# The 7x7 deformable stage: weighting the transposed source on GpSimd, preparing the next x on ScalarE

**Trace summary.** One profiled execution on the slowest core, in us unless ns is written; L12 is line 12 of the kernel. 1 busy time (PEld: TensorE's weight loads), 2 busy tenths in 40 slices (PEclk: granted clock), 3 DMA queues, 4 the chain that ended last, 5 costly groups with the idle time before them and its releaser, 6 DMA issues. The chain is left out here.

```text
span 6010.9 us, 116422 instructions
## 1 busy us (share of the span) xinstructions
PE 5372.6 (89%) x44140; PEld 3740.3 (62%) x44140; DVE 4679.6 (78%) x10427; ACT 3537.6 (59%) x4799; POOL 704.6 (12%) x848
## 2 busy tenths in 40 slices
PE   5999999999996898899988999889999996999798
PEld 2545545555442566777667775677756885555698
DVE  5988888888885699878898788987889995434333
ACT  2767767767772576556676566756667883211242
POOL 2111111111101102101121011030110000000000
PEclk9999999999998999999999999999999998999898
DMA  4212211211212454224643245532355333111798
GB/s 153 62 46 65 63 57 53 69 52 51 71 39 80 119 138 106 66 62 101 157 110 76 63 102 127 131 77 64 85 131 140 82 85 108 42 43 42 188 238 199
DMA packets 198318, 562.40 MB, mean 94 GB/s; under 512 B 64454, under 2 KB 78974, under 8 KB 167344
## 3 DMA queue, kind: packets, MB, share of 16 engines
q1 hardware_dynamic: 173408, 504.14, 33.2%
q0 software_dynamic: 24320, 50.37, 3.4%
HBM read 441.49 MB, written 62.15 MB: 84 GB/s over the span
## 5 line engine op out<-in xcount | busy, mean ns | idle before, releaser
L2618 PE MATMUL b_near_p<-b_near_work,b_near_hkt 64*128 64x160 f32 (+34 forms) x17600 | 1309.7, 301 | 134.2 <-DVE b_near_work L2495 120.2
L2618 PEld LDWEIGHTS b_near_p<-b_near_work,b_near_hkt 64*128 64x128 f32 x17600 | 1214.9, 192 | 250.6 <-DVE b_near_hkt L2479 110.4
L2441 ACT ACTIVATE b_near_work<-b_near_work,b_near_mcol 128x448 f32<-128x448 f32 (+8 forms) x944 | 537.9, 641 | 996.2 <-DVE b_near_work L2495 539.0
L2495 DVE TENSOR_TENSOR b_near_work<-b_near_work 128x224 f32<-128x224 f32 (+22 forms) x3200 | 917.1, 345 | 0.6
L2673 PE MATMUL b_near_p<-b_near_work,b_near_hkt 64*128 64x196 f32 (+16 forms) x8704 | 666.3, 302 | 104.3 <-DVE b_near_acc L2470 99.0
L2673 PEld LDWEIGHTS b_near_p<-b_near_work,b_near_hkt 64*128 64x128 f32 x8704 | 598.7, 191 | 247.5 <-DVE b_near_work L2587 209.8
L614 DVE TENSOR_REDUCE a_nm<-a_p_x 128x1 f16<-128x1024 f32 x512 | 625.8, 1222 | 156.1 <-PE a_p_x L466 149.3
L539 ACT ACTIVATE a_ex<-a_p_t 128x1024 f32<-128x1024 f32 x512 | 524.2, 1024 | 367.2 <-PE a_p_t L477 366.1
L2479 DVE TENSOR_TENSOR b_near_hkt<-b_near_room,b_near_dwr 128x512 f32<-128x512 f32 x800 | 558.9, 699 | 194.0 <-PE b_near_p L2618 189.1
L2445 ACT ACTIVATE b_near_work<-b_near_work,b_near_mrow 128x448 f32<-128x448 f32 (+7 forms) x1344 | 709.8, 607 | 0.0
L2470 DVE SCALAR_TENSOR_TENSOR b_near_acc<-b_near_p,b_near_dwc,b_near_acc 128x323 f32<-128x323 f32 (+14 forms) x1088 | 622.6, 575 | 49.9 <-PE b_near_p L2673 48.1
(11 more groups left out here) (250 smaller groups left out, 6295.1 us busy)
## 6 DMA issues: line engine op xcount, KB each, us to landing
b_near_work<-sampling_positions_near SPq DMA_DIRECT2D x272, 512.0 KB, 6.7
b_near_work<-sampling_positions_near SPq DMA_DIRECT2D x400, 256.0 KB, 4.8
d_win<-merged_kernels SPq DMA_DIRECT2D x192, 263.0 KB, 6.9
b_near_xin<-x SPq DMA_DIRECT2D x21, 1024.0 KB, 5.6
a_xr<-in_x SPq DMA_DIRECT2D x12, 1536.0 KB, 6.6
a_xh<-in_x SPq DMA_DIRECT2D x9, 1536.0 KB, 6.6
x<-a_xr SPq DMA_DIRECT2D x9, 1536.0 KB, 5.7
b_near_xr<-x SPq DMA_DIRECT2D x13, 1024.0 KB, 17.2
```

The costliest lines, as they stand in the source:

```text
L2441: last = e.activation(rx[:, u, xo[c]:xo[c + 1]].rearrange("p (a b) -> p a b", a=H), pp[:, b, 1, :].rearrange("p (a b) -> p a b", a=H)[:, : ...
L2495: e.tensor_tensor(S7[:, k % NS7, 0:(r1 - r0) * w].rearrange("p (a b) -> p a b", b=w), rx[:, u, xo[c]:xo[c + 1]].rearrange("p (a b) -> p a ...
L2618: last = e.matmul(ps[n][:, s, :].rearrange("p (a b) -> p a b", b=W)[:, a0 - 16 * n:z0 - 16 * n, c0:c1], turned7[64 * s:64 * s + 64, (BANDS ...
```

**Old kernel.**

| what | value |
|---|---|
| median of three runs | 6018.26 us |
| profiled execution, its own time | 6012.73 us |
| span of its trace | 6010.9 us |
| PE busy over the span | 5372.6 us (89%) |
| DVE busy | 4679.6 us (78%) |
| ACT busy | 3537.6 us (59%) |
| POOL busy | 704.6 us (12%) |
| L2479 weighting on DVE, 800 times | 558.9 us, 699 ns each |
| L2495 hat products on DVE, 3200 times | 917.1 us, 345 ns each |

**Computes.**

```python
def deform_depthwise(x, offsets, w, K, pad):
    ...
    def body(acc, inp):
        o_k, w_k, ky_k, kx_k = inp
        py = gy[None] + ky_k + o_k[:, 0]
        px = gx[None] + kx_k + o_k[:, 1]
        return (acc + sample(py, px) * w_k[None, :, None, None], None)
    acc, _ = jax.lax.scan(body, jnp.zeros_like(x), (off, wk, ky, kx))
    return acc

def deform_block(x, ow, ob, dw, pw, pb, K):
    offsets = conv2d(x, ow, ob, K // 2)
    return conv2d(deform_depthwise(x, offsets, dw, K, K // 2), pw, pb, 0)
```

**Modification.**

`weigh` moves from VectorE's queue to GpSimd's, where it runs all 200 bands of a 7x7 stage, with the grid additions and the low halves of x between them. ScalarE normalises x by `scale * x + bias` (`gnb` holds -mean * scale), copies the high halves and chunks, between the hats of given taps. Some waits of the x loads and of the sums for the 7x7 branch move with it.

```diff
-WEIGHED = 2
+GRID_BEHIND = 7
+LOW_FIRST, LOW_SECOND = 3, 8
...
+        def normalise_after(e, g, loads):
+            e.wait_ge(s_x.sem, s_x.at(loads * 16))
...
+            for s in range(2):
+                last = e.activation(xin[:, s, :], xin[:, s, :], ACT.Identity, bias=gnb[:, g, 2 + s:3 + s], scale=gnp[:, g, 2 + s, 1:2])
+            last.then_inc(s_hs.sem, 2)
...
+        def high_after(e, done):
...
+                e.copy(hs[:, s, :, :, 0], xin[:, s, :].rearrange("p (a b) -> p a b", a=H)).then_inc(s_hs.sem, 1)
+        def low_after(e, done):
...
+                e.tensor_tensor(hs[:, s, :, :, 1], xin[:, s, :].rearrange("p (a b) -> p a b", a=H), hs[:, s, :, :, 0], ALU.subtract).then_inc(s_hp.sem, 1)
+        def chunk_after(e):
+            for s in range(2):
+                for r in range(SIDE):
+                    last = e.copy(h8[:, SIDE * r:SIDE * r + SIDE, s, :, :].rearrange("p c i j -> p i c j"),
...
             def gpsimd(e):
-                if final:
+                if g == 2:
+                    grids = {k // SIDE + GRID_BEHIND: c for k, c in evac.items()}
...
+                    for q in range(TAPS * BANDS):
+                        weigh(e, q)
+                        if not final and q == LOW_FIRST * BANDS:
+                            low_after(e, pr * 10 + 10)
+                        if not final and q == LOW_SECOND * BANDS:
+                            low_after(e, pr * 10 + 14)
+                        if q in grids:
+                            gj, unit = blocks[grids[q]]
+                            add_grid(e, gj, unit, q_of(grids[q]), ring_of(grids[q])[1])
                     return
...
-                if g == 2:
-                    normalise_pair(e, 0, gns, loads + 1, pr * 10 + 10)
-                    pad_stacked(e, pr * 10 + 10)
...
             def scalar(e):
...
+                    if g == 2 and not final:
+                        if tap == LOW_FIRST - 1:
+                            normalise_after(e, 0, loads + 1)
+                            high_after(e, pr * 10 + 10)
+                            chunk_after(e)
+                        if tap == LOW_SECOND - 3:
+                            normalise_after(e, 1, loads + 2)
+                        if tap == LOW_SECOND:
...
+                            high_after(e, pr * 10 + 14)
+                        if tap == TAPS - 1:
+                            normalise_after(e, 2, loads + 3)
...
                 def pair(T):
...
-                            if c == 0 and BANDS * T + r + WEIGHED < BANDS * TAPS:
-                                weigh(BANDS * T + r + WEIGHED)
```

More of the change, by code:

```diff
@@ L1823, in layer1 @@
         gnp = a.sb("gnp", [P, G3, 4, 2])
+        gnb = a.sb("gnb", [P, G3, 4])
         base = a.sb("base", [M7, G3])
@@ L2015, in normalise_pair @@
             tick(e)
+        def normalise_after(e, g, loads):
+            e.wait_ge(s_x.sem, s_x.at(loads * 16))
+            tick(e)
+            for s in range(2):
+                last = e.activation(xin[:, s, :], xin[:, s, :], ACT.Identity, bias=gnb[:, g, 2 + s:3 + s], scale=gnp[:, g, 2 + s, 1:2])
+            last.then_inc(s_hs.sem, 2)
+        def high_after(e, done):
+            e.wait_ge(s_hs.sem, s_hs.at(done + 2))
+            tick(e)
+            for s in range(2):
+                e.copy(hs[:, s, :, :, 0], xin[:, s, :].rearrange("p (a b) -> p a b", a=H)).then_inc(s_hs.sem, 1)
+        def low_after(e, done):
+            for s in range(2):
+                e.wait_ge(s_hs.sem, s_hs.at(done + 3 + s))
+                tick(e)
+                e.tensor_tensor(hs[:, s, :, :, 1], xin[:, s, :].rearrange("p (a b) -> p a b", a=H), hs[:, s, :, :, 0], ALU.subtract).then_inc(s_hp.sem, 1)
+        def chunk_after(e):
+            for s in range(2):
+                for r in range(SIDE):
+                    last = e.copy(h8[:, SIDE * r:SIDE * r + SIDE, s, :, :].rearrange("p c i j -> p i c j"),
+                                  xin[:, s, r * CH * W:(r + 1) * CH * W].rearrange("p (i c j) -> p i c j", i=CH, c=SIDE))
+            last.then_inc(s_h8.sem, 1)
         def pad_stacked(e, done):
@@ L2369, in sync @@
                             load_x(e, 2, after)
-                    if g == 2 and tap == 4 and not final:
+                    if g == 2 and tap == LOW_FIRST + 2 and not final:
                         e.wait_ge(s_hp.sem, s_hp.at(pr * 6 + 8))
@@ L2386, in sync @@
                         e.wait_ge(ahead.sem, ahead.at(LOADS_OF[KS[nxt]]))
-            def gpsimd(e):
-                if final:
+            def weigh(e, q):
+                T, r = divmod(q, BANDS)
+                if r == 0:
+                    e.wait_ge(tp.s_dw[T % NDW].sem, tp.s_dw[T % NDW].at(16 * (T // NDW + 1)))
+                if q < BANDS:
+                    used(e, us[q])
+                    tick(e)
+                if q >= NWT:
+                    e.wait_ge(tp.s_m.sem, tp.s_m.at(SIDE * (q - NWT + 1)))
+                e.tensor_tensor(turned7[:, q % NWT, :, :], hkt7[:, SIDE * r:SIDE * r + SIDE, :], dwr[:, T % NDW, :].unsqueeze(1).broadcast_to([P, SIDE, P]),
+                                ALU.mult).then_inc(tp.s_w.sem, 1)
@@ new lines, in gpsimd @@
+            def gpsimd(e):
+                if g == 2:
+                    grids = {k // SIDE + GRID_BEHIND: c for k, c in evac.items()}
+                    assert final or len(grids) == len(blocks) and max(grids) < TAPS * BANDS
+                    for q in range(TAPS * BANDS):
[7 more added lines that the diff above has]
+                            add_grid(e, gj, unit, q_of(grids[q]), ring_of(grids[q])[1])
@@ L2390, in gpsimd @@
                     return
-                gns = [[gnp[:, gr, 2 * (g == 2) + s, :] for s in range(2)] for gr in range(G3)]
+                gns = [[gnp[:, gr, s, :] for s in range(2)] for gr in range(G3)]
                 if g == 0 and not far and pr > 0:
                     e.wait_ge(prev.s_w.sem, prev.s_w.at(TAPS_OF[K7] * BANDS))
+                    e.wait_ge(s_hs.sem, s_hs.at(pr * 10 + 10))
                     pad_sums(e)
                 if g == 0:
-                    e.wait_ge(s_gn.sem, s_gn.at(pr + 1))
+                    e.wait_ge(s_gn.sem, s_gn.at(2 * pr + 2))
@@ L2397, in gpsimd @@
                     tick(e)
-                if g == 2:
-                    normalise_pair(e, 0, gns, loads + 1, pr * 10 + 10)
-                    pad_stacked(e, pr * 10 + 10)
                 filled(e, us[UNITS_H - 1])
                 tick(e)
[L2403 to L2409, removed]
+                e.wait_ge(s_pw.sem, s_pw.at(stage * 4 + 4))
@@ L2410, in gpsimd @@
+                tick(e)
+                e.memset(acc[:], 0.0).then_inc(tp.s_g.sem, 1)
+                if g == 0:
                     chunk(e, 1, gns, loads + 1)
@@ L2413, in gpsimd @@
                 for c, (gj, unit) in enumerate(blocks):
[L2414 to L2422, removed]
                     add_grid(e, gj, unit, q_of(c), ring_of(c)[1])
@@ L2453, in scalar @@
                         take_sums(e, gp, stage)
+                    if g == 2 and not final:
[6 more added lines that the diff above has]
+                        if tap == LOW_SECOND:
+                            filled(e, conv_u[3])
+                            tick(e)
+                            high_after(e, pr * 10 + 14)
+                        if tap == TAPS - 1:
+                            normalise_after(e, 2, loads + 3)
             def vector(e):
@@ L2470, in add_up @@
                         e.scalar_tensor_tensor(total, G, dwc[:, g, tap:tap + 1], total, ALU.mult, ALU.add).then_inc(tp.s_g.sem, 1)
[L2472 to L2480, removed]
                 def pair(T):
@@ L2551, in vector @@
                     e.tensor_copy(gnp[:, :, 2:4, :], sh["gn"][:, :, ds(after, 2), :]).then_inc(s_gn.sem, 1)
+                    e.wait_ge(s_gn.sem, s_gn.at(2 * pr + 1))
+                    tick(e)
+                    e.scalar_tensor_tensor(gnb[:], gnp[:, :, :, 0], -1.0, gnp[:, :, :, 1], ALU.mult, ALU.mult).then_inc(s_gn.sem, 1)
                 for j in range(UNITS_H):
@@ L2559, in vector @@
                 if K not in QUARTERED:
[L2560 to L2563, removed]
                     for T in range(TAPS):
```

**Estimate beforehand.** VectorE's products and GpSimd's weighting, excluding each other, were to bound the 7x7 stages: +99 us in the last, +12 in each of three others, ScalarE's part counted little; total +135 us, 6150 us, range 6045 to 6270.

**Outcome.** The edit cost 4.2% of the run time.

The changed kernel takes 6267.32 us (median of four runs, 6257.25 to 6280.71) against 6016.41 us for the kernel before, taken beside it: a ratio of 1.0417, 95% interval 1.0393 to 1.0441, some 251 us slower. The forecast was 6150 us with a range of 6045 to 6270.

A forecast was written before the change was run, and what follows sets the result against it.

The forecast's parts named there:

- The cause, as predicted: 7x7 stages: two-input operations of VectorE and GpSimd exclude each other; a band costs 1.02 us products plus 1.1 us weighting.
- what goes to ScalarE costs nothing: Normalising and chunking lie in ScalarE's idle time and free GpSimd; little counted for them.
- The sum: Last 7x7 stage: 204 us of products plus 220 us of weighting, about 425 us, +99 us.
- The forecast's reading of 1.1 us: VectorE stands still 1.1 to 1.2 us per 512 elements, one weighting's size, while GpSimd runs two-input operations.
- The step that failed: Other three 7x7 stages: about 440 us against 428, +12 each, +36 together.
- The hiding term: Other three 7x7 stages: TensorE's convolutions and VectorE's offset work hide partly behind the longer products and weighting.
- The way to the other side: Exclusion for part of each weighting, VectorE losing under 0.6 us per band: towards 5890 us; chance of faster 0.11.
- the some 130 us: Most that perfect relief of VectorE could save: about 39 us in each of three stages, 17 in the last.

**Why the prediction was right about the side and short on the size.**

**The cause, as predicted: VectorE's products, with two inputs in SBUF, and GpSimd's weighting exclude each other.** The forecast took from one place in the trace of before, where four hat products of 196 elements needed 6.07 us in place of 1.17 beside a GpSimd operation, that VectorE stands still while GpSimd weighs, and that relief of VectorE would therefore turn into a longer band. This is the main cause of the 251 us. With only the products' second operand moved to PSUM, the changed kernel fell from 6267 to 5801 us, and the products from 567 to 332 ns on average. With the same operand, the kernel before took 5994 us in place of 6018. So moving the weighting is worth -193 us without the exclusion and +249 us with it. From trace to trace the products' busy time rose from 917.1 to 1608.3 us, 0.86 us for each of 800 weightings, more than the 0.70 us that a weighting itself took on VectorE.

The Trainium skill, SBUF — State Buffer, section "SBUF: two separate sides", says that VectorE and GpSimd share one pair of SBUF ports, which one of them holds for a whole instruction while the other is blocked, and that a VectorE operation with two SBUF inputs takes part in this against a GpSimd operation that reads SBUF. The traces agree: five products took 4.25 us beside three weightings and nine took 2.43 us without, and with one of the two inputs in PSUM they took 332 ns beside weightings of 1280 ns.

**Right: what goes to ScalarE costs nothing.** The forecast put the normalising and chunking into ScalarE's idle time and gave it next to no weight. With this part alone the kernel took 6017.87 us beside 6018.05, a ratio of 1.0003 (0.9991 to 1.0016).

**Near for the last stage, in part by luck.** The sum was 204 us of products and 220 us in which VectorE stands still for the weighting, 425 us, +99. The stage took 448.5 us against 333.9, +115. The terms were not met singly. The standstill was smaller: the products were busy for 383 us in place of 213, which is 170 us more, 0.85 us for a weighting where the forecast had 1.1. In its place came 58 us in which VectorE waited for TensorE to free rooms; the sum had no such term. The forecast's reading of 1.1 us was high, as the trace of before shows at the four products that took 6.07 us (timeline; start, duration, engine, line, count):

```profile
2363.66 1.50 POOL L2020 CAST b_near_halves<-b_near_xin 128x1024 f16<-128x1024 f32 x1
...
2364.17 1.19 DVE L2495 TENSOR_TENSOR b_near_work<-b_near_work 128x196 f32<-128x196 f32 x1
...
2365.12 2.22 POOL L2024 TENSOR_TENSOR b_near_halves<-b_near_xin,b_near_halves 128x1024 f16<-128x1024 f32 x1
...
2365.29 2.31 DVE L2495 TENSOR_TENSOR b_near_work<-b_near_work 128x224 f32<-128x224 f32 x1
```

The first of the four ran beside a cast of GpSimd's, which has one input, and not beside the two-input operations that the forecast named; so a one-input operation delayed a product too, to 1.19 us where products of this size take about 0.35. Only the second and third, 2.31 us each in place of about 0.38, ran beside the two-input operations: 3.9 us for 2048 elements, about 1.0 us for the size of one weighting.

Part of VectorE's waits goes with the clock. Before the change it was granted in full through the whole last stage; after it, in ten stretches of 113 us together, it stood at half, and 40 of VectorE's 58 us of waiting lie there. At the full clock, 335 us of the stage, 3503 matmul records at 22 to a band make 159 bands, about 2.11 us each. In the stretches at half TensorE was busy without a gap, and 967 records, 44 bands, took 2.56 us each: 44 x (2.56 - 2.11), about 20 us that the lower clock cost. Two stretches of the changed kernel, one at each level (length; busy time of TensorE, its weight load, VectorE, ScalarE, GpSimd; clock; DMA):

```profile
4852.20:4865.86 13.66, 13.57 (x110) 13.44 (x112) 8.14 (x14) 5.55 (x5) 8.00 (x7) 0.50 0.27 61
4867.00:4889.00 22.00, 16.57 (x228) 15.06 (x224) 21.27 (x48) 15.15 (x23) 17.44 (x10) 1.00 0.24 54
```

In the second VectorE is busy for 21.3 of 22 us, its standstill included, and TensorE for 16.6: the products set the pace. In the first TensorE, at half its clock, does. Before the first of these stretches TensorE had stood idle for 2.25 us, waiting for a weighted band.

**The step that failed: the other three stages.** The forecast let TensorE's convolutions and VectorE's offset work hide partly in the longer stage, about 440 us, +12 each. They took 495.0, 498.5 and 491.4 us against 437 to 438, +57 on average: 172 us where 36 were forecast, nearly all of the missing size. The hiding term is what was mis-sized. In the first of these stages VectorE was busy for 439 us, products with their standstill and offset work together, which is all that the forecast gave the stage. Beside that it stood idle for 56 us, nearly all of it until TensorE freed a room, almost as long as before the change (64 us); a stage of 440 us leaves no place for that wait. These are the groups before which VectorE stood idle, first before the change (2338 to 2775.5 us), then after it (2323 to 2818 us):

```profile
L2479 DVE TENSOR_TENSOR b_near_hkt<-b_near_room,b_near_dwr 128x512 f32<-128x512 f32 x200 | 141.0, 706 | 62.4 <-PE b_near_p L2618 61.1
...
L2538 DVE TENSOR_TENSOR b_near_work<-b_near_work 128x224 f32<-128x224 f32 (+26 forms) x800 | 409.7, 576 | 53.9 <-PE b_near_p L2660 51.4
```

TensorE's time without work is the same in a stage with convolutions (495 - 421 = 74 us) as in the last one without (448 - 377 = 71): the convolutions were put beside the waits, not into them. One place in the changed kernel's timeline shows how this can come about. TensorE has come back from a batch of convolution steps and freed several rooms at once, GpSimd has several weightings to catch up with, and products and weightings alternate: from 2597.9 us on, five products take 4.25 us between three weightings, and TensorE gets one product about every 1.3 us, and what it waits for is the product. Right behind that stretch VectorE's offset work follows (timeline of the first 7x7 stage; start, duration, engine, line, count):

```profile
2602.22 0.74 DVE L1909 TENSOR_SCALAR b_near_off<-b_near_p,b_near_ob 50x512 f32<-50x512 f32 x1
2602.99 0.69 DVE L1913 SCALAR_TENSOR_TENSOR b_near_off<-b_near_p,b_near_off 50x512 f32<-50x512 f32 x1
2603.72 1.27 DVE L1916 TENSOR_REDUCE b_near_mx<-b_near_off 50x1 f32<-50x512 f32 x2
...
2605.39 0.97 PE L2660 MATMUL b_near_p<-b_near_work,b_near_hkt 64*128 64x180 f32 x4 [2.62 <-DVE b_near_work L2538]
```

VectorE's offset work comes while no finished product is in store, and TensorE waits 2.62 us for the next. With the convolutions spread in single steps, in place of four at a time, the kernel took 6201.04 us, and TensorE's time without work in the first stage fell from 74 to 42 us. How much of the 57 us per stage belongs to the bursts is not settled: the last stage, which has no convolutions, fell by 17 us in the same run, and the clock, which in the first stage fell from 0.95 before the change to 0.92 after it, has a share that no run separates.

**The way to the other side did not come.** It asked for an exclusion that holds for part of a weighting only, with VectorE losing under 0.6 us per band, and put the time near 5890 us. The loss was 0.86 us. With the products' operand in PSUM, where the exclusion is gone, the time was 5801 us, below that figure, and moving the weighting saved 193 us, more than the some 130 us that the forecast gave as the most a relieved VectorE could save. TensorE did the last stage in 295 us, while its busy time of before, 309 of 326 us, had been taken for its least; fed in time, it was also busy for less, 293 us.

**What to carry to other kernels.**

In this kernel, moving a two-input operation from VectorE to GpSimd paid only when what stayed on VectorE did not read two SBUF operands (-193 us against +249). So before such a move look in the trace for a place where both already meet, and price the move by the time that VectorE stands still, not by the time it gives away. Where the two must run together, take one operand out of SBUF: here the same instructions went from 6267 to 5801 us by that alone. And do not count side work as hidden because a stage grows: here the engine that set the pace still waited 56 us of a stage for rooms, and the side work was paid beside the waits.

**What the runs showed of the hardware that was not expected.**

Where both engines had work waiting, it was not what TensorE needed next that decided whose turn it was. In one place the operations alternated: 5 products and 3 weightings took 4.25 us, 1.3 us of GpSimd between two products of about 0.3, although TensorE needs four products for one weighting. In another GpSimd was the one held up (timelines of the last stage of the changed kernel):

```profile
4846.32 4.79 DVE L2538 TENSOR_TENSOR b_near_work<-b_near_work 128x96 f32<-128x96 f32 x19
4846.36 5.88 POOL L2430 TENSOR_TENSOR b_near_hkt<-b_near_room,b_near_dwr 128x512 f32<-128x512 f32 x1
...
4852.29 16.00 PE L2660 MATMUL b_near_p<-b_near_work,b_near_hkt 64*128 64x140 f32 x146 [2.25 <-POOL b_near_hkt L2430]
```

Nineteen products went through at their own pace, 0.25 us each, while one weighting, 1.37 us at the median, took 5.88 us; then TensorE waited 2.25 us for the weighted band. Of the 800 weightings 55 took over 2 us. What decides between the two patterns is open.

And the loss brings a second one: TensorE's clock, granted in full (1.00) through the last stage before the change, was 0.87 on average there in the changed kernel, with stretches at the lower level of 1.2 GHz, in which a band took 2.56 us in place of 2.11.
